# Second attention of a two-layer kernel: which engine sums the first rows, when their parts are loaded, and in what order GpSimd works

## The chip, the cores and the metric

The kernel runs on one core of one Trainium2 chip. The metric is the device time of one execution in microseconds (us), as the median of several runs.

## The reference

Two layers run on x of 16 batches x 128 tokens x 256 values, with a context of 16 x 128 x 64 values. Each layer is an attention and a feed-forward part with residual sums. Only the second and third lines below meet here.

```python
x = x + L0_xattn(layernorm(x), ctx)        # 16 heads, low rank keys
x = x + L0_ffn(layernorm(x))               # 64 experts, top 8, capacity 64
x = x + L1_xattn(layernorm(x), ctx, ctx)   # 32 query heads, 8 key heads, head size 8
x = x + L1_ffn(layernorm(x))               # ternary weights, 832 hidden values
```

## The kernel before, in words

Every engine has an instruction stream of its own, written out by hand in the order in which it runs, and the streams meet in semaphores. A "row" b is one batch: 128 tokens on the 128 partitions, 256 values each, kept in the tile `X[:, b, :]`. VectorE, GpSimd, ScalarE and TensorE work on different rows at a time.

**The end of the experts.** The experts run in 32 jobs of two experts each. GpSimd (function `add`, L1696) adds each job's output, weighted, to one of three tensors in DRAM, `summed[0]` to `summed[2]`, by an indirect DMA; job j goes to `summed[j % 3]`, and the semaphore `added[j % 3]` counts the landings. Each `summed` holds two halves (even and odd experts of a job), and `summed[0]` holds the row of x itself too. So the new row is the sum of six pieces of 256 values.

**The sums.** SyncE's queue loads the six pieces with three DMAs of 256 KB a row (`sums_in`, L389) into the tile `YL`, which has two buffers (u = 0, 1) and lies in the memory of `NV`. It does so after all three `added` semaphores have come in (L406), and from row 2 on after `x2_ready` says that the sum two rows earlier is done, so that the buffer is free. Between these loads it also loads the keys of later rows (`keys_in`, L396). GpSimd's `total` (L1710) makes three additions: 768 values to 768 (L1714), 256 to 256 (L1715), and the last into `X` (L1716), each waiting for the one before, and raises `x2_ready`.

**The second attention, row by row.** For each row VectorE takes mean and variance (`bn_stats` L1181, `bn_aggr` L1187, `veps` L1188). GpSimd's `root` (L1634) makes 1/sqrt by a power, and VectorE normalises into `xq` (L1209). The row is then split into three bfloat16 parts in a tile `Q6`, which is in the memory of `FAB`: casts on VectorE (L1216, L1233) and a subtraction (L1222), and four operations on GpSimd (`queries1`, L1731 to L1743: L1736 twice, L1739, L1742). The last of these, L1742, lets TensorE turn the row round (L716), ScalarE copies it (L1519), and TensorE makes the scores (L734) in four groups j = 0 to 3, of which VectorE takes the maxima (`maxima1`, L1145, 1024 values to 8). The maxima go through a cast (L1204), L1213, L1219 and L1226, TensorE (L743), ScalarE (L1525) and two copies (L1162, L1163) into the exponentials (ScalarE L1535), values (TensorE L767) and outputs (VectorE L1153, L1154), which GpSimd adds to `X` (`add_outputs`, L1725).

**Who leads.** VectorE's turn `attend1(b)` (L1167) takes the groups 1 to 3 of row b+1, the outputs of row b-1, mean, variance and query split of row b+3, and group 0 of row b+2. Its turns are b = -3, -2, and so on. GpSimd's turn `attend1(b)` (L1745) copies the values of row b+1 (L1722), sums row b+5, adds the outputs of row b-1, and makes root and casts of row b+3. Ahead of its turns GpSimd has a start of its own (L1758 to L1766): sums of rows 0 and 1, root and casts of row 0, sum of 2, root and casts of 1, sum of 3, root and casts of 2, sum of 4, and then the turns 0 and 1.

Of the kernel before, what the change touches and what calls it, by code (L numbers as in the profile page):

```python
# [10 lines left out]
ALU = mybir.AluOpType  # L11
# [12 lines left out]
FT = 7  # L24
# [49 lines left out]
def build(nc, x, ctx, fold, gate_t, wgu, wd, w1, w2, consts, out):  # L74
    es = ExitStack()
    with es:
# [3 lines left out]
        def sem(name):  # L80
            return es.enter_context(nc.semaphore(name))
# [86 lines left out]
        YL = NV[:, 0:2 * 2 * NSUM * D].rearrange("p (u q d) -> p u q d", u=2, q=2 * NSUM)  # L168
# [57 lines left out]
        dve_own = sem("dve_own"); act_own = sem("act_own"); pool_own = sem("pool_own")  # L226
# [24 lines left out]
        added = [sem(f"added{q}") for q in range(NSUM)]; zero_ready = sem("zero_ready"); tok_ready = sem("tok_ready"); blank_ready = sem("blank_ready")  # L251
# [4 lines left out]
        ld_w12 = sem("ld_w12"); w2_cleared = sem("w2_cleared"); wsum_ready = sem("wsum_ready")  # L256
# [12 lines left out]
        yl_in = [sem("yl_in0"), sem("yl_in1")]; x2_ready = sem("x2_ready")  # L269
# [31 lines left out]
        def _(sp):  # L301
# [33 lines left out]
            sp.wait_ge(blank_ready, 1)  # L335
# [5 lines left out]
            sp.wait_ge(zero_ready, 1)  # L341
# [64 lines left out]
            for q in range(NSUM):  # L406
                sp.wait_ge(added[q], len(range(q, NPE, NSUM)) * 16)
            for b in range(7):
                sums_in(b, b % 2)
            for b in range(4, B):  # L410
                if b + 3 < B:
                    sums_in(b + 3, (b + 3) % 2)
                keys_in(b)
# [7 lines left out]
        def _(pe):  # L421
# [162 lines left out]
            def route_places(b, u):  # L584
# [3 lines left out]
                if isinstance(b, int) and b == 1:  # L588
                    pe.wait_ge(wsum_ready, 1)
# [309 lines left out]
        def _(dve):  # L899
# [13 lines left out]
            nc.vector.tensor_copy(XG[:, 0, XW:XT], CO[:, C_NONE:C_NONE + 1]).then_inc(blank_ready, 1)  # L913
# [252 lines left out]

            def attend1(b, u):  # L1167
# [67 lines left out]
            for b in range(-3, 2):  # L1235
                attend1(b, b % 2)
# [98 lines left out]
        def _(act):  # L1335
# [21 lines left out]
            pieces = [(w, c, W1F[:, (c * 2 + w) * F1:(c * 2 + w) * F1 + F1]) for c in range(2) for w in range(2)]  # L1357
            pieces += [(2, c, W2F[:, c * FT * D // 2:(c + 1) * FT * D // 2]) for c in range(2)]
# [97 lines left out]
            act.sem_inc(wsum_ready, 1)  # L1456
# [148 lines left out]
        def _(pool):  # L1605
# [266 lines left out]
```

## Time and profile before

| what | value |
|---|---|
| time, median of 3 runs | 688.84 us (687.69 to 692.4) |
| the profiled execution: its own time | 690.99 us |
| the profiled execution: span of the profile | 689.0 us |
| busy in the span: TensorE / VectorE / ScalarE / GpSimd | 80% / 68% / 59% / 53% |
| chain that ended last: TensorE / VectorE / issue / GpSimd / DMA | 36% / 16% / 15% / 12% / 11% |
| sums of the second attention (L1714) in that chain | 3.9% of the span |

The span is what the profiler recorded; 1.99 us of the execution's own time lie around it. The busy shares are means over stages with different limits, so the place of a change must be read from the stage in which it lies: the experts end at about 425 us of the span, the second attention runs from there to about 610 us, and the feed-forward part fills the rest. In the views a line is the line number of the kernel before. PE is TensorE, DVE is VectorE, ACT is ScalarE, POOL is GpSimd, and SPq is SyncE's queue of DMA issues. NV, MID, WOW and FAB are large tiles whose memory several smaller ones share in turn: the sums show as NV<-NV, keys and turned queries as WOW, and the query parts as FAB.

### The profile page before, as it was taken

The numbers are of one execution on the slowest core, as the hardware profiler recorded it, in microseconds if no ns is written. First come the engines' busy times: TensorE is split into PE (matmuls) and PEld (weight loads), VectorE is DVE, ScalarE is ACT, GpSimd is POOL, SyncE is SP. The second block draws the span as 40 slices with busy tenths as digits, with TensorE's granted clock in tenths as the row PEclk, the third lists the DMA queues.
The fourth block names the chain that finished last, engine by engine and source line by source line (L and its number), as shares of the span: only waits on it lengthen the run. The fifth ranks groups of instructions, "written<-read, shape, count | busy, mean of one in ns | idle before, by whom it ended". The sixth has DMA issues, their size and how long they took to land.

```text
span 689.0 us, 13948 instructions
## 1 busy us (share of the span) xinstructions
PE 550.8 (80%) x4162; PEld 384.5 (56%) x4162; DVE 466.8 (68%) x1380; ACT 404.4 (59%) x1092; POOL 364.4 (53%) x478
## 2 busy tenths in 40 slices
PE   5996989999999999674577894177888889968886
PEld 4886677777787777453444452143455445435554
DVE  1145577777777788654235564187999999759995
ACT  1245776886666656423323341036888888858886
POOL 3410136666666666666225686676766664134441
PEclk9997899999999999897679998569999999999999
DMA  9869998212000100079899796525223300000001
GB/s 331 312 201 219 275 380 281 76 58 75 30 28 16 48 14 11 9 186 216 269 279 312 154 156 123 180 93 160 85 90 115 114 23 13 0 1 24 30 30 38
DMA packets 66304, 87.08 MB, mean 126 GB/s; under 512 B 11123, under 2 KB 53773, under 8 KB 66128
## 3 DMA queue, kind: packets, MB, share of 16 engines
q1 hardware_dynamic: 50896, 71.70, 34.0%
q0 software_dynamic: 10752, 9.51, 7.4%
q10 hardware_dynamic: 4608, 5.26, 2.6%
q8 instruction: 26, 0.43, 0.3%
q14 instruction: 22, 0.18, 0.1%
HBM read 53.47 MB, written 48.71 MB: 148 GB/s over the span
## 4 chain that ended last, share of the span: by engine, by line
PE 36%; DVE 16%; issue 15%; POOL 12%; DMA 11%; ACT 8%; SPq 1%; POOLq 1%; DVEq 1%; ACTq 0%
PE PS L512 6%; DMA XG<-sent 5%; PE PS L551 5%; PE PS L563 5%; PE PS L524 4%; POOL NV L1714 4%; PE PS L540 3%; DVE nm L1145 2%; ACT P L1397 2%; PE PS L675 2%; DMA summed<-X 2%; PE PS L690 2%; POOL NV L1715 2%; POOL X L1729 1%; POOL rstd L1637 1%
## 5 line engine op out<-in xcount | busy, mean ns | idle before, releaser
L1653 POOL DMA_INDIRECT sent<-XR,where x128 | 135.7, 1060 | 42.2 <-issue 39.5
L1397 ACT ACTIVATE P<-PS,nmx 128x128 f32<-128x128 f32 x256 | 90.9, 379 | 20.4 <-DVE nmx L962 20.4
L1535 ACT ACTIVATE P<-PS 128x512 f32<-128x512 f32 x128 | 72.6, 598 | 12.3 <-PE PS L752 10.6
L1145 DVE TENSOR_REDUCE nm<-PS 128x8 f32<-128x1024 f32 x64 | 77.7, 1214 | 1.9 <-PE PS L734 1.8
L1702 POOL DMA_INDIRECT summed<-OS,SI x32 | 49.9, 1559 | 42.9 <-issue 22.8
L512 PE MATMUL PS<-xnT,NV 128*128 128x128 f32 x512 | 62.2, 282 | 0.8 <-ACT xnT L1384 0.8
L512 PEld LDWEIGHTS PS<-xnT,NV 128*128 128x128 f32 x512 | 61.1, 198 | 2.7 <-issue 1.0
L563 PE MATMUL PS<-NV,MID 128*128 128x256 f32 x256 | 61.4, 385 | 0.0
L1397 ACT ACTIVATION_READ_ACCUMULATOR P<-PS,nmx 128x1 f32 x256 | 55.6, 217 | 0.0
L1637 POOL TENSOR_TENSOR rstd<-veps,negroot 128x1 f32<-128x1 f32 x48 | 27.6, 576 | 47.4 <-DVE veps L937 41.8
L752 PE MATMUL PS<-WOW 120*128 120x512 bf16 x128 | 47.4, 393 | 5.9 <-ACT P L1535 2.5
L1519 ACT COPY WOW<-PS 96x1024 bf16<-96x1024 bf16 x32 | 31.8, 1001 | 30.9 <-PE PS L716 30.9
L563 PEld LDWEIGHTS PS<-NV,MID 128*128 128x128 f32 x256 | 46.5, 191 | 5.2
L962 DVE TENSOR_REDUCE nmx<-PS 128x4 f32<-128x512 f32 x64 | 40.9, 683 | 11.1 <-PE PS L524 10.8
L540 PE MATMUL PS<-CO,P 128*128 128x128 f32 x256 | 38.2, 288 | 11.9 <-ACT MID L1391 6.4
L734 PE MATMUL PS<-WOW 96*128 96x256 bf16 x256 | 42.0, 291 | 3.8 <-DVE nm L1145 2.6
L1404 ACT COPY MID<-PS 128x512 f32<-128x512 f32 x32 | 18.8, 587 | 40.9 <-PE PS L540 40.9
L524 PEld LDWEIGHTS PS<-KK,MID 64*128 64x128 f32 x512 | 31.9, 192 | 17.3 <-issue 17.1
L1666 POOL TENSOR_TENSOR rstd<-veps,negroot 128x1 f32<-128x1 f32 x16 | 10.1, 634 | 59.4 <-DVE veps L937 59.4
L716 PE MATMUL PS<-identb,FAB 128*96 128x128 bf16 x256 | 21.4, 233 | 25.0 <-POOL FAB L1742 22.6
L551 PE MATMUL PS<-MID,VD 128*64 128x512 f32 x128 | 34.1, 653 | 8.5 <-issue 7.9
L955 DVE TENSOR_TENSOR P<-P,rden 128x1024 f32<-128x1024 f32 x32 | 39.2, 1225 | 1.1
(239 smaller groups left out, 1290.9 us busy)
## 6 DMA issues: line engine op xcount, KB each, us to landing
NV<-summed SPq DMA_DIRECT2D x48, 256.0 KB, 3.2
summed<-YS SPq DMA_DIRECT2D x2, 4224.0 KB, 31.2
sent<-XG SPq DMA_DIRECT2D x1, 5136.0 KB, 31.6
XG<-sent ACTq DMA_DIRECT2D x32, 160.5 KB, 3.6
WOW<-wgu SPq DMA_DIRECT2D x9, 384.0 KB, 6.0
turned<-KKA SPq DMA_DIRECT2D x16, 192.0 KB, 3.0
WOW<-turned SPq DMA_DIRECT2D x16, 192.0 KB, 4.0
WOW<-fold SPq DMA_DIRECT2D x3, 992.0 KB, 15.4
```

The source lines that it names most:

```text
L512: last = mm(bank[4 + q][:, p * 128:p * 128 + 128], N[:, c, q * 4 + p, :], xnT[:, u, c, :], start=(c == 0), stop=(c == 1))
L524: last = mm(bank[q * 2 + par][:, p * 128:p * 128 + 128], qT[64 * par:64 * par + 64, u, q * 4 + p, :], KK[64 * par:64 * par + 64, u, :], st ...
L540: last = nc.tensor.transpose(bank[4 + par][:, p * 128:p * 128 + 128], P[:, u, q * 8 + par * 4 + p, :], identf)
L551: last = mm(bank[4 + q][64 * par:64 * par + 64, :], VD[:, u, :], PT[:, q * 2 + par, :], start=True, stop=True)
L563: last = mm(bank[6][:, 0:D], cT[:, q, p * 128:p * 128 + 128], V[:, q * 4 + p, :], start=(q + p == 0), stop=(q * 4 + p == NP0 - 1))
L734: last = mm(bank[j % 2 * 2 + g // 2][:, g % 2 * 256:g % 2 * 256 + 256], QT[0:KR1, u, j // 2, g, j % 2, :], KT[0:KR1, r, 2 * j:2 * j + 2, : ...
L752: mm(bank[4 + kv % 2], KT[0:KM1, r, kv, :], QT[0:KM1, u, kv // 4, :, kv // 2 % 2, :], start=True, stop=True).then_inc(b_psum, 1)
L1145: nc.vector.tensor_reduce(nm[:, w, j * 8:j * 8 + 8], PS[:, j % 2 * 2:j % 2 * 2 + 2, :].rearrange("p a (k t) -> p (a k) t", t=128), AX.X, A ...
L1397: ins = nc.scalar.activation(P[:, u, h, :], bank[h // 4][:, (h % 4) * 128:(h % 4) * 128 + 128], ACT.Exp, bias=nmx[:, u, h:h + 1], accum_ou ...
L1535: nc.scalar.activation(PE1[:, kv, :], bank[4 + kv % 2], ACT.Exp, scale=SCALE1).then_inc(e_ready, 1)
L1653: nc.gpsimd.indirect_dma_start(sent, bass.IndirectOffsetOnAxis(ap=where[:, r, k:k + 1], axis=0), XR[:, r, :], None, bounds_check=E * CAP - ...
L1702: nc.gpsimd.indirect_dma_start(summed[j % NSUM], bass.IndirectOffsetOnAxis(ap=SI[:, j:j + 1], axis=0), OS[:, j % OUTS, :], None, bounds_ch ...
```

## The change

VectorE gets a `total` of its own and sums rows 0, 1 and 2; GpSimd keeps the sums of rows 3 to 15. Rows 0 and 1 get sum buffers `YF` of their own in the memory of `MID`, with semaphores `yl_first`; rows 2 and 3 are then the first users of `YL` and are loaded without a wait. The loads of rows 0 and 1 go out by sum: those from `summed[2]` after `added[2]`, then those from `summed[0]`, then those from `summed[1]`. On GpSimd the roots and casts of rows 0 to 3 stand ahead of the sums of rows 4 and 5. Three semaphores go away by merging (`blank_ready` into `zero_ready`, `wsum_ready` and `act_own` into `abs_summed`), with the same instructions around them.

```diff
-        YL = NV[:, 0:2 * 2 * NSUM * D].rearrange("p (u q d) -> p u q d", u=2, q=2 * NSUM)
+        YL = [NV[:, u * 2 * NSUM * D:(u + 1) * 2 * NSUM * D].rearrange("p (q d) -> p q d", q=2 * NSUM)
+              for u in range(2)]
+        YF = [MID[:, u * 2 * NSUM * D:(u + 1) * 2 * NSUM * D].rearrange("p (q d) -> p q d", q=2 * NSUM)
+              for u in range(2)]
...
@@ sync
-            def sums_in(b, u):
-
-                since(sp, x2_ready, b - 1)
+            def sum_in(b, q):
+
+                YB, signal = (YF[b], yl_first[b]) if b < 2 else (YL[b % 2], yl_in[b % 2])
+                sp.dma_start(YB[:, 2 * q:2 * q + 2, :], sums[q][b * S:b * S + S, :, :]).then_inc(signal, 16)
+
+            def sums_in(b):
+
+                if b > 3:
+                    sp.wait_ge(x2_ready, b - 1)
                 for q in range(NSUM):
-                    sp.dma_start(YL[:, u, 2 * q:2 * q + 2, :],
-                                 sums[q][b * S:b * S + S, :, :]).then_inc(yl_in[u], 16)
+                    sum_in(b, q)
...
-            for q in range(NSUM):
+            for j in range(NPE - NSUM, NPE):
+                q = j % NSUM
                 sp.wait_ge(added[q], len(range(q, NPE, NSUM)) * 16)
-            for b in range(7):
-                sums_in(b, b % 2)
+                for b in range(2):
+                    sum_in(b, q)
+            for b in range(2, 7):
+                sums_in(b)
...
@@ vector
+            def total(b, Y, signal):
+
+                dve.wait_ge(signal, 16 * NSUM)
+                hold(dve)
+                link(nc.vector.tensor_tensor(Y[:, 0:3, :], Y[:, 0:3, :], Y[:, 3:6, :], ALU.add))
+                link(nc.vector.tensor_tensor(Y[:, 0, :], Y[:, 0, :], Y[:, 1, :], ALU.add))
+                nc.vector.tensor_tensor(X[:, b, :], Y[:, 0, :], Y[:, 2, :], ALU.add).then_inc(x2_ready, 1)
...
-            for b in range(-3, 2):
+            for b in range(-3, -1):
+                total(b + 3, YF[b + 3], yl_first[b + 3])
+                attend1(b, b % 2)
+            total(2, YL[0], yl_in[0])
+            for b in range(-1, 2):
                 attend1(b, b % 2)
...
@@ gpsimd
             values1(0, 0)
-            total(0, 0)
-            for b in range(3):
-                total(b + 1, (b + 1) % 2)
+            for b in range(4):
                 root(b + B, b % 2)
+                if b == 2:
+                    total(3, 1)
+                if b == 3:
+                    values1(1, 1)
                 queries1(b, b % 2)
             total(4, 0)
-            for b in range(2):
-                attend1(b, b % 2)
+            total(5, 1)
+            attend1(1, 1)
```

The orders below name the instructions by their lines in their own kernel, so the numbers after the change are some 10 to 25 higher. GpSimd after its casts of row 2, before the change: L1714 to L1716 is a sum (row 4, then row 5), L1722 the values of row 1, L1637 the root of row 3, and L1736 on are the casts of row 3.

```order
L1714 TENSOR_TENSOR NV<-NV 128x768 [waits yl_in0]
L1715 TENSOR_TENSOR NV<-NV 128x256 [waits pool_own]
L1716 TENSOR_TENSOR X<-NV 128x256 [waits pool_own]
L1722 COPY V<-CT 128x8x8
L1714 TENSOR_TENSOR NV<-NV 128x768 [waits yl_in1]
L1715 TENSOR_TENSOR NV<-NV 128x256 [waits pool_own]
L1716 TENSOR_TENSOR X<-NV 128x256 [waits pool_own]
L1637 TENSOR_TENSOR rstd<-veps,negroot 128x1 [waits var_ready]
L1736 CAST FAB<-xq 128x32x8 [waits xq_ready]
L1736 CAST FAB<-xq 128x32x8
```

GpSimd at the same place after the change: L1659 is the root of row 3, L1758 to L1764 are its casts, L1736 to L1738 the sums of rows 4, 5 and, behind the values, 6.

```order
L1659 TENSOR_TENSOR rstd<-veps,negroot 128x1 [waits var_ready]
L1744 COPY V<-CT 128x8x8
L1758 CAST FAB<-xq 128x32x8 [waits xq_ready]
L1758 CAST FAB<-xq 128x32x8
L1761 CAST FAB<-xq 128x32x8 [waits xr_ready]
L1764 TENSOR_TENSOR FAB<-xq,FAB 128x32x8 [waits xm_ready]
L1736 TENSOR_TENSOR NV<-NV 128x768 [waits yl_in0]
L1737 TENSOR_TENSOR NV<-NV 128x256 [waits pool_own]
L1738 TENSOR_TENSOR X<-NV 128x256 [waits pool_own]
L1736 TENSOR_TENSOR NV<-NV 128x768 [waits yl_in1]
L1737 TENSOR_TENSOR NV<-NV 128x256 [waits pool_own]
L1738 TENSOR_TENSOR X<-NV 128x256 [waits pool_own]
```

The sums of rows 4 and 5 have moved from ahead of row 3's root to behind its casts, and there they stand ahead of row 4's root, together with the sum of row 6, which stood there before too.

VectorE at the end of row 1's split after the change: L1254 is the last cast of row 1, L1184 to L1186 are the sum of row 2, and L1158 is group 1 of the maxima of row 0, which before followed the cast directly.

```order
L1158 TENSOR_REDUCE nm<-PS 128x8 [waits a_psum]
L1254 CAST FAB<-xq 128x32x8 [waits xr_ready]
L1184 TENSOR_TENSOR NV<-NV 128x768 [waits yl_in0]
L1185 TENSOR_TENSOR NV<-NV 128x256 [waits dve_own]
L1186 TENSOR_TENSOR X<-NV 128x256 [waits dve_own]
L1158 TENSOR_REDUCE nm<-PS 128x8 [waits a_psum]
L1202 BN_STATS st<-X 128x6 [waits x2_ready]
L1158 TENSOR_REDUCE nm<-PS 128x8 [waits a_psum]
```

Three additions now stand between row 1's last cast and row 0's maxima.

SyncE's queue, the loads of the pieces of rows 0 to 3 before the change, all behind the three `added` semaphores:

```order
L399 DMA WOW<-turned 96x1024 x3
L393 DMA NV<-summed 128x2x256 [waits added2,added1,added0]
L393 DMA NV<-summed 128x2x256 x5
L393 DMA NV<-summed 128x2x256 [waits x2_ready]
L393 DMA NV<-summed 128x2x256 x2
L393 DMA NV<-summed 128x2x256 [waits x2_ready]
```

And after it:

```order
L409 DMA WOW<-turned 96x1024 x3
L397 DMA MID<-summed 128x2x256 [waits added2]
L397 DMA MID<-summed 128x2x256
L397 DMA MID<-summed 128x2x256 [waits added0]
L397 DMA MID<-summed 128x2x256
L397 DMA MID<-summed 128x2x256 [waits added1]
L397 DMA MID<-summed 128x2x256
L397 DMA NV<-summed 128x2x256 x6
L397 DMA NV<-summed 128x2x256 [waits x2_ready]
```

Each pair of loads of rows 0 and 1 (now in MID) waits for its own sum alone, and the six loads of rows 2 and 3 follow without a wait.

## Rows read from the trace of the kernel before

**Rows 1.** Waits, 430 to 500 us: engine, line, releaser; us in total, times, longest.

```profile
DVE st L1181 <- POOL X L1716: 13.0, 1, 13.0
```

**Rows 2.** Windows: busy time (count) by engine, TensorE clock, DMA share, GB/s.

```profile
core 0: us, PE busy (x) PEld busy (x) DVE busy (x) ACT busy (x) POOL busy (x), PEclk, DMA share, GB/s
...
430.00:435.00 5.00, 0.00 (x0) 0.00 (x0) 0.00 (x0) 0.00 (x0) 0.00 (x0) 0.50 0.86 263
...
470.00:475.00 5.00, 4.71 (x27) 2.39 (x28) 3.69 (x8) 2.19 (x4) 2.90 (x5) 0.66 0.48 158
483.00:560.00 77.00, 68.21 (x553) 38.64 (x551) 72.38 (x169) 64.58 (x106) 53.68 (x82) 1.00 0.30 93
```

**Rows 3.** Chain that ended last, 423 to 436 us: start, us, what.

```profile
424.76 4.53 DMA summed<-OS,SI
...
430.28 4.62 DMA NV<-summed
```

**Rows 4.** Timeline of VectorE, row 0: start, us, line, op, shapes, [idle before].

```profile
438.62 0.43 DVE L1181 BATCH_NORM_STATS2 st<-X 128x6 f32<-128x256 f32 x1 [13.05 <-POOL X L1716]
...
439.41 0.15 DVE L1188 TENSOR_SCALAR veps<-mv 128x1 f32<-128x1 f32 x1
442.40 0.41 DVE L1209 TENSOR_SCALAR xq<-X,mv,rstd 128x256 f32<-128x256 f32 x1 [2.84 <-POOL rstd L1637]
...
443.71 0.37 DVE L1233 CAST FAB<-xq 128x256 bf16<-128x256 f32 x1
```

**Rows 5.** Timeline of GpSimd, same columns.

```profile
435.08 1.79 POOL L1714 TENSOR_TENSOR NV<-NV 128x768 f32<-128x768 f32 x1 [8.44 <-DMA NV<-summed]
...
444.30 0.66 POOL L1742 TENSOR_TENSOR FAB<-xq,FAB 128x256 bf16<-128x256 f32 x1
...
464.53 1.81 POOL L1714 TENSOR_TENSOR NV<-NV 128x768 f32<-128x768 f32 x1
...
472.63 0.67 POOL L1742 TENSOR_TENSOR FAB<-xq,FAB 128x256 bf16<-128x256 f32 x1 [2.10 <-DVE FAB L1233]
```

**Rows 6.** DMA issues, 418 to 485 us: what, queue, count, KB each, median landing.

```profile
NV<-summed SPq DMA_DIRECT2D x27, 256.0 KB, 3.3
```

**Rows 7.** Groups by line, whole span: count, busy us, mean ns of one.

```profile
L1637 POOL TENSOR_TENSOR rstd<-veps,negroot 128x1 f32<-128x1 f32 x48 | 27.6, 576 | 47.4 <-DVE veps L937 41.8 <-DVE veps L1309 4.1 <-ACT KKA L1340 1.5
...
L955 DVE TENSOR_TENSOR P<-P,rden 128x1024 f32<-128x1024 f32 x32 | 39.2, 1225 | 1.1
...
L1222 DVE TENSOR_TENSOR xq<-xq,FAB 128x256 f32<-128x256 f32 x16 | 7.0, 434 | 0.1
```

**Rows 8.** Timeline of VectorE, rows 1 to 4 and later rows.

```profile
448.95 0.41 DVE L1209 TENSOR_SCALAR xq<-X,mv,rstd 128x256 f32<-128x256 f32 x1 [4.02 <-POOL rstd L1637]
...
451.28 0.28 DVE L1233 CAST FAB<-xq 128x256 bf16<-128x256 f32 x1
...
454.27 0.15 DVE L1188 TENSOR_SCALAR veps<-mv 128x1 f32<-128x1 f32 x1
...
456.39 0.41 DVE L1209 TENSOR_SCALAR xq<-X,mv,rstd 128x256 f32<-128x256 f32 x1 [0.58 <-POOL rstd L1637]
...
459.88 0.29 DVE L1233 CAST FAB<-xq 128x256 bf16<-128x256 f32 x1
...
463.00 0.15 DVE L1188 TENSOR_SCALAR veps<-mv 128x1 f32<-128x1 f32 x1
...
464.62 1.76 DVE L1204 CAST M<-nm 128x32 bf16<-128x32 f32 x1
468.57 0.41 DVE L1209 TENSOR_SCALAR xq<-X,mv,rstd 128x256 f32<-128x256 f32 x1 [2.19 <-POOL rstd L1637]
...
479.03 0.41 DVE L1209 TENSOR_SCALAR xq<-X,mv,rstd 128x256 f32<-128x256 f32 x1 [0.18 <-POOL rstd L1637]
...
507.65 0.41 DVE L1209 TENSOR_SCALAR xq<-X,mv,rstd 128x256 f32 x1 [0.36 <-POOL rstd L1637]
...
517.17 0.41 DVE L1209 TENSOR_SCALAR xq<-X,mv,rstd 128x256 f32 x1 [0.31 <-POOL rstd L1637]
```

More of the change, by code:

```diff
@@ L250, in build @@
         hT_ready = sem("hT_ready"); down_psum = sem("down_psum"); os_ready = sem("os_ready")
-        added = [sem(f"added{q}") for q in range(NSUM)]; zero_ready = sem("zero_ready"); tok_ready = sem("tok_ready"); blank_ready = sem("blank_ready")
+        added = [sem(f"added{q}") for q in range(NSUM)]; zero_ready = sem("zero_ready"); tok_ready = sem("tok_ready");
         sum_begun = sem("sum_begun"); idx_ready = sem("idx_ready")
@@ L284, in parts_of @@
                 2).to_broadcast([128, B * 4, n, DH])
+        pieces = [(w, c, W1F[:, (c * 2 + w) * F1:(c * 2 + w) * F1 + F1]) for c in range(2) for w in range(2)]
+        pieces += [(2, c, W2F[:, c * FT * D // 2:(c + 1) * FT * D // 2]) for c in range(2)]
         def hold(eng):
@@ L588, in route_places @@
                 if isinstance(b, int) and b == 1:
-                    pe.wait_ge(wsum_ready, 1)
+                    pe.wait_ge(abs_summed, len(pieces))
                     mm(bank[7][:, D + E:D + E + 6], ones[:, :], wsum[:, :, :].rearrange("p w c -> p (w c)"),
@@ L1355, in a1_of @@
                                bank[p % 2][0:KC, 0:256]).then_inc(fold_a1_out, 1)
-            pieces = [(w, c, W1F[:, (c * 2 + w) * F1:(c * 2 + w) * F1 + F1]) for c in range(2) for w in range(2)]
-            pieces += [(2, c, W2F[:, c * FT * D // 2:(c + 1) * FT * D // 2]) for c in range(2)]
             a1_of(0)
@@ L1368, in weight_sums @@
                     nc.scalar.activation(scratch[:, 0:piece.shape[-1]], piece, ACT.Abs,
-                                         accum_out=wsum[:, w, c:c + 1]).then_inc(act_own, 1)
-                    act.wait_ge(act_own, n + 1)
+                                         accum_out=wsum[:, w, c:c + 1]).then_inc(abs_summed, 1)
+                    act.wait_ge(abs_summed, n + 1)
             def weights_rounded(first):
@@ L1455, in _ @@
             weight_sums(3)
-            act.sem_inc(wsum_ready, 1)
             for b in range(3, 5):
@@ L1710, in total @@
             def total(b, u):
-                pool.wait_ge(yl_in[u], b * (8 * NSUM) + (16 * NSUM - 8 * NSUM * u))
+                pool.wait_ge(yl_in[u], b * (8 * NSUM) - 8 * NSUM * u)
                 hold(pool)
-                ch.link(nc.gpsimd.tensor_tensor(YL[:, u, 0:3, :], YL[:, u, 0:3, :], YL[:, u, 3:6, :], ALU.add))
-                ch.link(nc.gpsimd.tensor_tensor(YL[:, u, 0, :], YL[:, u, 0, :], YL[:, u, 1, :], ALU.add))
-                nc.gpsimd.tensor_tensor(X[:, b, :], YL[:, u, 0, :], YL[:, u, 2, :], ALU.add).then_inc(x2_ready, 1)
+                ch.link(nc.gpsimd.tensor_tensor(YL[u][:, 0:3, :], YL[u][:, 0:3, :], YL[u][:, 3:6, :], ALU.add))
+                ch.link(nc.gpsimd.tensor_tensor(YL[u][:, 0, :], YL[u][:, 0, :], YL[u][:, 1, :], ALU.add))
+                nc.gpsimd.tensor_tensor(X[:, b, :], YL[u][:, 0, :], YL[u][:, 2, :], ALU.add).then_inc(x2_ready, 1)
             def values1(b, u):
```

13 lines of the change are left out of this document (6 added, 7 removed).

## The prediction, as it was put on record

> **What bounds the kernel here.** I read the waits of the stage first. Between the experts and the second attention everything hangs on one row: VectorE waits 13.0 us for GpSimd's first sum [rows 1]. The chain tells why. The last indirect add starts at 424.76 and has landed 4.53 us later, at 429.29; only then do the loads of the six pieces go out, and row 0's last one has landed at 430.28 + 4.62 = 434.90 [rows 3]. The reader is to see a fill, not a loop: its cost is paid once. The timelines show what follows. GpSimd sums row 0 from 435.08 [rows 5], VectorE starts its statistics at 438.62, and though `veps` is done at 439.41 + 0.15, it stands idle for 2.84 us until 442.40, since GpSimd sums row 1 ahead of the root [rows 4]. The same instruction, the normalising L1209, is my clock for the rest: row 1 at 448.95, row 2 at 456.39, row 3 at 468.57, row 4 at 479.03 [rows 8]. Later rows follow 9.52 us apart (507.65 and 517.17), and in that loop L1209 still waits 0.3 us for GpSimd's root each time [rows 8]: GpSimd and VectorE hand the row to each other, and the loop has no slack to take back what is lost, and none to waste what is won. So the question is only how much earlier or later **row 4's L1209** comes, at 479.03 before. TensorE is busy for 68.21 of 77 us in the loop at full clock [rows 2] and isn't what sets it.
>
> **Part 1, the loads.** Four of the six loads of rows 0 and 1 leave up to 4 us earlier, and only the pair from `summed[1]` waits for 429.29. But they don't get a free bus: a load is 256 KB [rows 6], and 430 to 435 us moved only 263 GB/s at a DMA share of 0.86 [rows 2], so four loads take 4.0 us, on engines that the adds and keys are using. Bounds: nothing gained, 434.90; or the last load finds an empty queue. A load takes 3.3 us in the median, which gives 432.6 [rows 6]; most of the loads behind that median had others ahead of them, so I set this bound at 432.0. I take the middle, 433.4, a gain of 1.5 us, with 1.4 on either side.
>
> **Part 2, VectorE's sum.** It isn't in the trace; its nearest rows are an f32 product of 1024 elements, 1225 ns, and a difference of 256, 434 ns [rows 7]: 1.03 ns an element, so 0.96 + 0.43 + 0.43 us, and some 0.14 us for each of three handovers (L1181 ends at 439.05 and L1188 starts at 439.41, with one short instruction between) give 2.24 us. GpSimd's took from 435.08 to 438.62, 3.54 us [rows 4, 5]. Gain for row 0: 1.3 us. Bounds: 1.8 and 3.0 us.
>
> **Part 3, row 0's root** no longer stands behind row 1's sum. From `veps` done, 0.1 us of handover and the root's 0.58 us [rows 7] leave some 0.7 of the 2.84 us idle: gain 2.1. Row 0's L1209 comes at 433.4 + 0.18 + 2.24 + 0.79 + 0.15 + 0.7 = 437.5, 4.9 us earlier.
>
> **Part 4, row 1.** Its distance was 6.55 us. Now VectorE ends L1233 1.68 us after L1209 [rows 4], sums for 2.24, and needs 1.64 more from statistics to L1209: 5.6, and with 0.35 for contention (part 6) 5.9. L1209 at 443.4, 5.5 us earlier.
>
> **Part 5, rows 2 and 3.** Row 2's distance was 7.44, with GpSimd's sum of row 3 in it. VectorE reaches L1233 after 2.33 us, and `veps` of the next row was done 3.14 later, behind two groups of maxima [rows 8]. Now the sum of row 2 stands between, 2.24 and 0.3 of contention: `veps` done at 8.0, root until 8.7, and then GpSimd starts the 768-element sum of row 3. VectorE's cast L1204 came 4.74 us after L1233 in the next row (459.88 to 464.62) and is due here at 9.2 to 9.6, inside that sum. **Here the trace speaks against the change**: at 464.62 this cast of 32 elements took 1.76 us, four times as long as a difference of 256 [rows 7], and ended with the GpSimd sum that had started at 464.53 and ran 1.81 [rows 5, 8]. I price the cast to GpSimd's end, 10.55, and L1209 at 10.6: 454.0, only 2.4 us earlier than before. Row 3's distance was 12.18, in which GpSimd made two sums ahead of the root. Now L1233 comes at 3.49 + 0.5 of contention, `veps` 3.12 after it and the root right behind [rows 8]; L1204 follows at 4.0 + 4.74, L1209 at 9.05 us: 463.05, **5.5 us earlier**.
>
> **Part 6, what the two engines take from each other.** VectorE's 768-element sums of rows 1 and 2 start just where GpSimd wants L1742 (at 444.30, right behind L1233 at 443.71 [rows 4, 5]). Bounds: they don't disturb each other; or each waits for the other in full, 0.7 us for row 1, 0.6 for row 2, and 1.1 in row 2's split beside the end of GpSimd's sum. I took half of each, since rows 8 show one such stall, of a cast, and none of an f32 sum. The Trainium skill, "SBUF — State Buffer", section "SBUF: two separate sides", says that a VectorE operation with two SBUF inputs and a GpSimd one that reads SBUF shut each other out for a whole instruction. The stalled cast agrees; by the rule the full price holds for the sums too.
>
> **Part 7, row 4: the bill.** GpSimd's sums of rows 4 and 5 are only moved. L1742 of row 3 starts 4.06 us after L1209 and ends 0.67 later [rows 5, 8]; before, L1209 of row 4 came 5.73 after that, with values, sum 6, outputs and root between. Now two sums stand in between as well: 2 x 3.4 = 6.8 us. The loads of row 6 also need the sum of row 4 done, 8.1 us after L1209; three issues (1.0) and 3.3 to land [rows 6] make it 12.4, where GpSimd is ready at 11.7: 0.7 us more. Distance 4.73 + 6.8 + 0.7 + 5.73 = 18.0 against 10.46. VectorE has nothing to hide this with: its next group is row 4's own. **L1209 of row 4 at 463.05 + 18.0 = 481.0, 2.0 us later than before**, and from there the loop runs as it did. The merged semaphores keep the same instructions: nothing.
>
> **The sum.** Gains until row 3: 5.5. Lost at row 4: 7.5. The profiled execution took 690.99 us (span 689.0 and 1.99 around it) and becomes 693.0; the same 2.0 us on the median of 688.84 give 690.8.
>
> **Rivals.**
> - *No contention.* The sums disturb nobody and the cast L1204 falls beside the sum of row 3 without a stall: 0.35 + 0.3 + 0.5 + 1.4 = 2.55 us less, so 0.5 us faster, 688.3; with the loads at their early bound 1.9 faster, 686.9. For it: only one stall in the rows. Against: it is in just this pair of instructions.
> - *Full contention*: another 0.35 + 0.3 + 0.6 (row 2's split) = 1.25 us: 692.1. The page named above would have it so.
> - *The loads win nothing*, as the adds of the last jobs are slowed by the loads beside them: 1.5 us more, 692.3.
> - *The slower side, TensorE's clock.* VectorE and TensorE now stand still for 6 to 7 us before row 4's L1209. Between 470 and 475, after a shorter pause, the granted clock was 0.66 in the mean, between its levels of 1.2 and 2.4 GHz [rows 2]. TensorE's loop has 9.52 - 8.4 = 1.1 us of slack a row at full clock; at half clock a row would take some 17 us. If the clock falls in the pause and stays low for most of a row, 4 to 8 us come on top: 697. It decides once the clock is low for over 1 us of work after row 4's L1209. Against: from 483 to 560 it was at its upper level throughout.
> - *The change gives more than I count*: GpSimd's delayed sums are hidden since the loop has slack that I don't see. Then the 5.5 us of row 3 stay: 683.3. The 0.3 us waits of L1209 in every later row [rows 8] speak against it.
>
> **How the numbers follow.** Forecast (half contention, 690.8): 0.40. Full contention 0.18, loads win nothing 0.10, no contention 0.17, clock 0.09, gain kept 0.06. These make 1.00. Adding the bounds of parts 1 and 2 (1.4 and 0.8 on either side, hardly together) to the contention cases gives 686.5 to 694.5; one end of the clock case takes the range to 695.5, and a little of the kept gain to 686.0. About 1% (6.9 us) is what a measurement of this kernel can tell from no change. Only the kept gain at its best, or something unseen, is faster by that: 0.05. Slower by that needs the upper half of the clock case: 0.06. Within 1%: 0.89.
>
> **What would show it.** Right: row 0's L1209 some 5 us after the statistics' old place, so near 437.5; VectorE's 768-element sums near 0.96 us; L1204 of row 0 near 1.4 us long; row 3's L1209 near 463 and row 4's near 481, with VectorE idle for some 6 us before it and three sums on GpSimd in a row; then 9.52 us a row. Wrong: a row 4 earlier than 479, or a loop whose distance differs from 9.52, which would mean that something else than GpSimd's root sets it.

## The result, and the profile after

The changed kernel took 693.27 us in the median of 20 runs (689.8 to 696.34), the kernel before 690.36 in 20 runs (685.43 to 694.18). The medians lie 2.9 us apart. The ratio of the two kernels is given as 1.0049 with a 95% interval of 1.003 to 1.0067, which is 3.4 us (2.1 to 4.6) slower, and I use the ratio from here on; 2.0 us slower was forecast. The profiled execution took 692.55 us with a span of 690.7 us (690.99 and 689.0 before).

**The last add and the loads.** The chain that ended last in the changed kernel, 420 to 436 us; columns are start, us, and what:

```profile
420.24 6.45 DMA summed<-OS,SI
...
426.70 4.00 DMA MID<-summed
...
430.84 0.97 DVE MID L1184
```

Set this beside [rows 3]. The last indirect add started at 420.24 and took 6.45 us to land, not 4.53; the last load of row 0 then took 4.00. So row 0's pieces were there 430.71 - 420.24 = 10.47 us after the add's start, and 434.90 - 424.76 = 10.14 in the kernel before. The early loads won nothing here: four of them had gone out before the add landed, and it landed 1.9 us later after its start than before (e2_loads_late, below, takes them away). The chain goes on with VectorE's first addition.

The experts ended 4.5 us earlier than in the trace before, for which nothing in the change is a reason, and so I don't compare absolute times of the two traces. From here on I count from the start of the last add; a number "at 14.3" is so many us after it, and is a row's start less that of the add.

**Rows 0 and 1.** VectorE's timeline of the changed kernel (start, us, line, operation, shapes, idle time before it and what ended it):

```profile
430.84 0.96 DVE L1184 TENSOR_TENSOR MID<-MID 128x768 f32<-128x768 f32 x1 [9.79 <-DMA MID<-summed]
...
432.86 0.43 DVE L1202 BATCH_NORM_STATS2 st<-X 128x6 f32<-128x256 f32 x1
...
434.50 0.41 DVE L1230 TENSOR_SCALAR xq<-X,mv,rstd 128x256 f32<-128x256 f32 x1 [0.69 <-POOL rstd L1659]
...
436.10 1.14 DVE L1184 TENSOR_TENSOR MID<-MID 128x768 f32<-128x768 f32 x1
437.27 0.77 DVE L1185 TENSOR_TENSOR MID<-MID 128x256 f32<-128x256 f32 x1
...
440.34 0.41 DVE L1230 TENSOR_SCALAR xq<-X,mv,rstd 128x256 f32<-128x256 f32 x1 [0.74 <-POOL rstd L1659]
```

These answer to [rows 4]. VectorE starts its sum 0.13 us after the pieces are there and its statistics 2.02 us later, and waits 0.69 us for the root where it waited 2.84. Row 0's L1230 (L1209 of the kernel before) is at 434.50 - 420.24 = 14.3, before at 17.6. The second sum is slower: 1.14 and 0.77 us instead of 0.96 and 0.42. GpSimd's timeline says why:

```profile
436.40 1.37 POOL L1764 TENSOR_TENSOR FAB<-xq,FAB 128x256 bf16<-128x256 f32 x1
...
443.13 1.21 POOL L1764 TENSOR_TENSOR FAB<-xq,FAB 128x256 bf16<-128x256 f32 x1 [0.92 <-DVE FAB L1254]
...
448.55 1.80 POOL L1736 TENSOR_TENSOR NV<-NV 128x768 f32<-128x768 f32 x1
...
466.24 1.81 POOL L1736 TENSOR_TENSOR NV<-NV 128x768 f32<-128x768 f32 x1
...
469.61 1.81 POOL L1736 TENSOR_TENSOR NV<-NV 128x768 f32<-128x768 f32 x1
...
474.35 1.80 POOL L1736 TENSOR_TENSOR NV<-NV 128x768 f32<-128x768 f32 x1 [1.14 <-DMA NV<-summed]
...
478.39 0.55 POOL L1659 TENSOR_TENSOR rstd<-veps,negroot 128x1 f32<-128x1 f32 x1
```

L1764 took 1.37 us, where L1742 took 0.66 [rows 5]. GpSimd's operation begins at 436.40 and has to wait for VectorE's addition to end at 437.24; VectorE's next one begins at 437.27, waits until 437.77 in turn, and is done 0.27 later. The same happens at 443.13.

**Rows 2 to 5.** VectorE again:

```profile
449.12 1.28 DVE L1225 CAST M<-nm 128x32 bf16<-128x32 f32 x1
450.31 0.40 DVE L1230 TENSOR_SCALAR xq<-X,mv,rstd 128x256 f32<-128x256 f32 x1
...
454.75 0.29 DVE L1254 CAST FAB<-xq 128x256 bf16<-128x256 f32 x1
...
459.95 0.41 DVE L1230 TENSOR_SCALAR xq<-X,mv,rstd 128x256 f32<-128x256 f32 x1
...
479.05 0.41 DVE L1230 TENSOR_SCALAR xq<-X,mv,rstd 128x256 f32<-128x256 f32 x1 [5.58 <-POOL rstd L1659]
...
490.29 0.41 DVE L1230 TENSOR_SCALAR xq<-X,mv,rstd 128x256 f32 x1 [0.19 <-POOL rstd L1659]
```

The cast L1225 took 1.28 us instead of 0.18: it began inside the 768-element sum of row 3 that GpSimd had started at 448.55 and ended with it. Then the three sums of rows 4, 5 and 6 stand one behind the other on GpSimd (466.24, 469.61, 474.35), row 4's root comes at 478.39, and VectorE has been idle for 5.58 us when it starts L1230 at 479.05. Row 4 is at 58.8, before at 54.3 [rows 3, 8]. But row 5 follows 11.24 us later, not 9.52. TensorE's busy time, clock and DMA share in windows around row 4's L1230:

```profile
core 0: us, PE busy (x), PEclk, DMA share, GB/s
470.00:474.00 4.00, 1.83 (x17) 0.90 0.61 197
474.00:478.00 4.00, 1.47 (x8) 0.50 0.80 233
...
482.00:484.00 2.00, 2.00 (x13) 0.50 0.25 87
484.00:486.00 2.00, 2.00 (x10) 0.50 0.00 0
486.00:488.00 2.00, 2.00 (x14) 0.78 0.00 0
```

TensorE's own timeline has two pauses there:

```profile
472.17 0.65 PE L729 MATMUL PS<-identb,FAB 128*96 128x128 bf16 x8 [2.84 <-DVE OA L1167]
...
480.76 0.49 PE L756 MATMUL PS<-identb,M 128*24 128x128 bf16 x3 [5.29 <-DVE M L1247]
```

The granted clock went to its lower level, 1.2 GHz, between 473 and 474, when TensorE had just begun to work again behind a first pause of 2.84 us, and it was low throughout the second, of 5.29. From 480.76 on TensorE works at it, without a gap from 482 on (2.00 of 2.00 us), until between 486 and 488. In the second trace of this kernel the clock fell at the end of the first pause too, was back at its upper level by 480, and fell again near the end of the second pause, between 483 and 484.

### The profile page after: what moved, and what is told of

It reads as the page before. It is cut to its first block, busy times and chain, and to the rows that moved or that the text cites. A ratio compares the mean times of both kernels' runs of the same rounds, so it can differ in the third digit from the quotient of the medians.

```text
span 690.7 us, 13947 instructions
## 1 busy us (share of the span) xinstructions
PE 549.6 (80%) x4162; PEld 382.3 (55%) x4162; DVE 473.9 (69%) x1389; ACT 404.3 (59%) x1092; POOL 356.5 (52%) x469
## 3 DMA queue, kind: packets, MB, share of 16 engines
q0 software_dynamic: 10752, 9.51, 7.4%
## 4 chain that ended last, share of the span: by engine, by line
PE 35%; issue 19%; DVE 17%; DMA 10%; POOL 10%; ACT 8%; DVEq 1%; POOLq 1%; SPq 0%; ACTq 0%
DMA XG<-sent 5%; PE PS L564 5%; PE PS L525 4%; PE PS L576 4%; PE PS L537 4%; PE PS L553 3%; POOL NV L1736 3%; PE PS L688 2%; DVE nm L1158 2%; PE PS L703 2%; DMA P<-fold 2%; DMA turned<-KKA 1%; POOL rstd L1659 1%; POOL X L1751 1%; PE PS L765 1%
## 5 line engine op out<-in xcount | busy, mean ns | idle before, releaser
L1557 ACT ACTIVATE P<-PS 128x512 f32<-128x512 f32 x128 | 72.6, 598 | 16.7 <-PE PS L765 15.0
L1158 DVE TENSOR_REDUCE nm<-PS 128x8 f32<-128x1024 f32 x64 | 77.8, 1215 | 2.9 <-PE PS L747 2.5
L1659 POOL TENSOR_TENSOR rstd<-veps,negroot 128x1 f32<-128x1 f32 x48 | 27.7, 576 | 66.4 <-DVE veps L950 40.8
L525 PE MATMUL PS<-xnT,NV 128*128 128x128 f32 x512 | 60.1, 276 | 0.8 <-ACT xnT L1407 0.8
L525 PEld LDWEIGHTS PS<-xnT,NV 128*128 128x128 f32 x512 | 59.0, 192 | 2.7 <-issue 0.8
L1688 POOL TENSOR_TENSOR rstd<-veps,negroot 128x1 f32<-128x1 f32 x16 | 10.1, 633 | 59.9 <-DVE veps L950 59.9
```

The costliest lines, as they stand in the source:

```text
L525: last = mm(bank[4 + q][:, p * 128:p * 128 + 128], N[:, c, q * 4 + p, :], xnT[:, u, c, :], start=(c == 0), stop=(c == 1))
L1158: nc.vector.tensor_reduce(nm[:, w, j * 8:j * 8 + 8], PS[:, j % 2 * 2:j % 2 * 2 + 2, :].rearrange("p a (k t) -> p (a k) t", t=128), AX.X, A ...
L1557: nc.scalar.activation(PE1[:, kv, :], bank[4 + kv % 2], ACT.Exp, scale=SCALE1).then_inc(e_ready, 1)
```

## The experiments

Each line of this table is one trace, and it is worked out from the timelines: the start of the last indirect add, the time after it at which row 0's pieces were there (by the chain, or, where the chain passed elsewhere, by the start of VectorE's first sum less 0.13), the normalising instruction of rows 0, 3, 4, 5 and 15 after it, and the ratio to the kernel before of the same chip with its interval.

| kernel | add's start | pieces | row 0 | row 3 | row 4 | row 5 | row 15 | ratio |
|---|---|---|---|---|---|---|---|---|
| before | 424.76 | 10.1 | 17.6 | 43.8 | 54.3 | 63.8 | 158.5 | |
| before, again | 426.70 | 10.0 | 17.5 | 43.7 | 54.2 | 63.7 | 158.4 | 1.0009 (0.9984 to 1.0033) |
| changed | 420.24 | 10.5 | 14.3 | 39.7 | 58.8 | 70.1 | 165.1 | 1.0049 (1.003 to 1.0067) |
| changed, again | 425.03 | 10.8 | 14.6 | 39.7 | 58.1 | 69.4 | 164.1 | 1.0066 (1.0049 to 1.0083) |
| e1_order | 422.22 | 9.9 | 13.7 | 42.7 | 53.1 | 62.7 | 157.3 | 0.9963 (0.9936 to 0.999) |
| e2_loads_late | 421.13 | 11.0 | 14.8 | 40.1 | 59.5 | 70.1 | 164.9 | 1.0079 (1.0046 to 1.0112) |
| e3b_before_loads | 423.68 | 9.2 | 16.7 | 42.9 | 52.4 | 61.9 | 156.7 | 0.9974 (0.9953 to 0.9995) |
| e4_one_less | 421.92 | 9.3 | 13.1 | 36.7 | 51.3 | 62.0 | 156.8 | 0.996 (0.9937 to 0.9984) |
| e5_te_busy | 427.34 | 9.3 | 13.1 | 38.3 | 56.6 | 66.1 | 160.8 | 1.0037 (1.0012 to 1.0063) |
| e6_sum4_early | 424.50 | 9.4 | 13.1 | 36.8 | 48.0 | 57.5 | 152.2 | 0.989 (0.9861 to 0.9918) |
| e7_last_add_in_gap | 423.52 | 9.4 | 13.2 | 36.8 | 47.7 | 57.1 | 150.7 | 0.9832 (0.9802 to 0.9862) |
| e10_sum_after_split | 423.43 | 9.3 | 13.1 | 39.6 | 58.0 | 69.2 | 163.8 | 1.0075 (1.0053 to 1.0097) |

My theory after the result was that the loss lies in the order on GpSimd: three sums ahead of row 4's root. The rivals were VectorE's sums with their contention, the loads, and the clock.

**e1_order** puts back one thing: on GpSimd the sums of rows 4 and 5 stand ahead of row 3's root again.

```diff
-            for b in range(4):
+            for b in range(3):
                 root(b + B, b % 2)
                 if b == 2:
                     total(3, 1)
-                if b == 3:
-                    values1(1, 1)
                 queries1(b, b % 2)
             total(4, 0)
-            total(5, 1)
-            attend1(1, 1)
+            for b in range(2):
+                attend1(b, b % 2)
```

> The changed kernel with one part undone: GpSimd's sums of rows 4 and 5 stand again ahead of row 3's root (VectorE still sums rows 0 to 2, the loads still go by sum). I measure from the start of the last indirect add, since the stages before it differ from run to run: row 4's normalising instruction came 54.3 us after it in the kernel before and 58.8 in the changed one. Theory (the three sums in a row ahead of row 4's root are the loss): row 3's comes later, at some 43.3 (39.7 in the changed kernel), but row 4's at 54.0, 5 us earlier than in the changed kernel, and row 5's at 63.5 instead of 70.1; the time is 4 to 6 us under the changed kernel's and within 1 us of the kernel before. Rival (VectorE's sums and the contention are the loss): row 4's stays at 57 or later and the time within 2 us of the changed kernel's.

Row 3 at 42.7, row 4 at 53.1, row 5 at 62.7: row 5 is 7.4 us earlier than in the changed kernel (0.6 of them were there at row 0 already, whose pieces came earlier), and the ratio is 0.9963, faster than the kernel before. VectorE's waits at row 3 and row 4, in its timeline:

```profile
464.87 0.41 DVE L1230 TENSOR_SCALAR xq<-X,mv,rstd 128x256 f32<-128x256 f32 x1 [2.19 <-POOL rstd L1659]
...
475.36 0.42 DVE L1230 TENSOR_SCALAR xq<-X,mv,rstd 128x256 f32<-128x256 f32 x1 [0.17 <-POOL rstd L1659]
```

Row 3 pays 3.5 us for having two sums ahead of its root again (13.13 us behind row 2 instead of 9.64), and row 4 follows after 10.49 us instead of 19.10. The theory holds: without this one edit the change is worth 1.1 us by row 15, and with it the change loses about 6.

**e2_loads_late** puts back the loads alone.

```diff
-            for j in range(NPE - NSUM, NPE):
-                q = j % NSUM
+            for q in range(NSUM):
                 sp.wait_ge(added[q], len(range(q, NPE, NSUM)) * 16)
-                for b in range(2):
-                    sum_in(b, q)
-            for b in range(2, 7):
+            for b in range(7):
                 sums_in(b)
```

> The changed kernel with the loads of rows 0 and 1 put back behind all three sums; buffers, sums and order stay as changed. Theory (the early loads only slow the last add, which took 6.45 us to land instead of 4.53): the last add lands after 4.5 us again, row 0's pieces are there 10.1 us after its start (10.5 in the changed kernel), and row 4's normalising instruction and the time are within 0.7 us of the changed kernel's. Rival (loading by sum does win its 1.5 us): the pieces come at 12, and the time is 1.5 us longer than the changed kernel's.

```profile
421.13 5.01 DMA summed<-OS,SI
...
427.13 5.02 DMA MID<-summed
```

The last add landed after 5.01 us, near the 4.53 and 4.94 of the two traces of before, so it is the early loads that slow it to 6.1 to 6.8 us, where they are kept. But row 0's pieces came at 427.13 + 5.02 - 421.13 = 11.0, between the theory's 10.1 and the rival's 12, so neither held: the early loads slow the add and still win 0.2 to 0.5 us against this kernel. That the pieces come later than in the kernel before may be since rows 2 and 3 need no wait any more: twelve loads go out in one burst instead of six, and row 0's may share the engines with them. No run shows this by itself.

**e3b_before_loads** is the kernel before with the change's loads and buffers; GpSimd sums every row in the old order. (`blank_ready` and `wsum_ready` are merged away here too, as two new semaphores need their room: e3_before_loads, the same kernel without the merging, could not be built and gave no time.)

```diff
-            for q in range(NSUM):
+            for j in range(NPE - NSUM, NPE):
+                q = j % NSUM
                 sp.wait_ge(added[q], len(range(q, NPE, NSUM)) * 16)
+                for b in range(2):
+                    sum_in(b, q)
...
+                Y = YF[b] if isinstance(b, int) and b < 2 else YL[u]
...
-                ch.link(nc.gpsimd.tensor_tensor(YL[:, u, 0:3, :], YL[:, u, 0:3, :], YL[:, u, 3:6, :], ALU.add))
+                ch.link(nc.gpsimd.tensor_tensor(Y[:, 0:3, :], Y[:, 0:3, :], Y[:, 3:6, :], ALU.add))
```

> The kernel before with only the loads changed (and the merged semaphores that make room for the two new ones): rows 0 and 1 have buffers of their own and are loaded by sum, rows 2 and 3 without a wait; GpSimd still makes every sum in the old order. Theory (the loads win nothing here): row 0's pieces are there 10 us after the last add's start, as before (10.1), row 4's normalising instruction comes at 54 to 54.7 (54.3 before), the time within 0.7 us of the kernel before. Rival (by sum they win 0.5 to 1.5 us): pieces at 8.6 to 9.6, row 4 earlier by as much.

The rival was right: the pieces were there at 9.2, 0.9 us earlier, and the time was 1.8 us shorter (0.9974). Another 1 us came at row 4, which followed row 3 by 9.50 instead of 10.46. The windows of TensorE in this kernel and, below it, in the second trace of the kernel before, which I ran for this question:

```profile
467.00:470.00 3.00, 1.74 (x16) 1.00 0.91 304
470.00:473.00 3.00, 2.91 (x23) 1.00 0.07 22
```

```profile
470.00:473.00 3.00, 0.88 (x8) 0.80 0.71 199
473.00:476.00 3.00, 3.00 (x18) 0.63 0.39 138
```

> The kernel before once more, for a second trace of it: pieces at 10.1, row 4's normalising instruction 9.5 to 10.5 us behind row 3's (10.46 in the first trace, with the granted clock low for some 3 us; 9.50 in e3b_before_loads, which has the same order there). If the clock is what differs, 9.5 goes with a clock at its upper level there.

In the kernel before the clock falls at the end of TensorE's pause ahead of row 4 in both traces, and both have 10.46 or 10.47 us there; in e3b_before_loads it stays at 1.00 and the distance is 9.50. (In e1_order it fell too, and the distance is 10.49.) In all three TensorE starts again 1.72 us after row 3's normalising instruction, so the whole difference lies behind its pause, where the clock differs. So the 10.46 us of [rows 8], which I took for GpSimd's work, most likely held 1 us of clock; no run here forces the clock at this place. TensorE's pause was 1.98 us long in e3b_before_loads, and 2.67 and 2.78 in the two traces of the kernel before. What made it shorter is open.

**e4_one_less** changes the order on GpSimd in two ways: row 3 is summed ahead of row 2's root, and a turn sums row b+4, not b+5.

```diff
-                norm, rows, value, back = turn_has(b, 3, 5, 1, -1)
+                norm, rows, value, back = turn_has(b, 3, 4, 1, -1)
...
-                    total(b + 5, 1 - u)
+                    total(b + 4, u)
...
             for b in range(4):
+                if b == 2:
+                    pool.wait_ge(x2_ready, 3)
+                    total(3, 1)
                 root(b + B, b % 2)
-                if b == 2:
-                    total(3, 1)
                 if b == 3:
...
             total(4, 0)
-            total(5, 1)
             attend1(1, 1)
```

> The changed kernel with GpSimd's order put otherwise: it sums row 3 ahead of row 2's root (once VectorE's sum of row 2 is done), and in every turn it sums row b+4 instead of b+5, so that only the sum of row 4, then values, the sum of row 5, outputs and row 4's root follow row 3's casts. Theory (the place of the sums on GpSimd is the whole loss): row 0's cast of the maxima no longer lies beside a GpSimd sum and takes 0.2 us instead of 1.28; row 4's normalising instruction comes 52.6 to 54 us after the last add's start, 5 to 6 us earlier than in the changed kernel, and the time is 0 to 2 us under the kernel before. Rival (summing one row less ahead starves VectorE in the loop): rows more than 9.6 us apart.

The cast took 0.18 us, row 2 followed row 1 by 8.98 us instead of 9.97, and row 4 was at 51.3, even earlier than I thought. Row 5 followed row 4 by 10.72 us, with the granted clock at 0.50 from 472 to 478, and from there rows follow 9.53 us apart. VectorE's waits:

```profile
449.61 0.18 DVE L1225 CAST M<-nm 128x32 bf16<-128x32 f32 x1
...
468.50 0.43 DVE L1202 BATCH_NORM_STATS2 st<-X 128x6 f32<-128x256 f32 x1 [2.77 <-POOL X L1738]
...
473.21 0.41 DVE L1230 TENSOR_SCALAR xq<-X,mv,rstd 128x256 f32<-128x256 f32 x1 [0.58 <-POOL rstd L1659]
```

What is left is a wait of 2.77 us, for the sum of row 4, with row 4's statistics.

**e6_sum4_early** moves that sum, too, into time in which GpSimd is idle.

```diff
                 queries1(b, b % 2)
+                if b == 2:
+                    total(4, 0)
-            total(4, 0)
             attend1(1, 1)
```

> The kernel of e4_one_less with GpSimd's sum of row 4 moved from behind row 3's casts to ahead of row 3's root, where GpSimd was idle for 2.6 us. In e4_one_less VectorE still waited 2.8 us for that sum with row 4's statistics, and row 4 followed row 3 by 14.6 us. Theory (a GpSimd sum costs only where GpSimd has no idle time): row 3's normalising instruction comes 0.8 us later (37.5 us after the last add's start), row 4's 10.5 to 11.5 later, at 48 to 49 instead of 51.3, and the time is 2 to 3 us under that of e4_one_less, 4 to 5 us under the kernel before. Rival (another engine has become the bound of the fill): row 4 stays at 50.5 or later.

Row 4 at 48.0, the time 683.55 us (0.989), 6.2 us less by row 15 than in the kernel before. GpSimd's timeline:

```profile
457.17 1.81 POOL L1736 TENSOR_TENSOR NV<-NV 128x768 f32<-128x768 f32 x1
...
460.54 0.55 POOL L1659 TENSOR_TENSOR rstd<-veps,negroot 128x1 f32<-128x1 f32 x1
...
467.80 1.81 POOL L1736 TENSOR_TENSOR NV<-NV 128x768 f32<-128x768 f32 x1
...
471.87 0.55 POOL L1659 TENSOR_TENSOR rstd<-veps,negroot 128x1 f32<-128x1 f32 x1
```

One sum (467.80) stands between row 3's casts and row 4's root (471.87), and row 3 lost nothing (36.8 against 36.7): its root, at 460.54, came 0.8 us later after the add than in e4_one_less, but VectorE had maxima to take until then. The change's edits together with this order are worth this much, as GpSimd's sums now lie where it waits anyway; what the order alone would give the kernel before, no run shows.

**e5_te_busy** adds matmuls whose results are overwritten to the changed kernel, in TensorE's pause ahead of row 4.

```diff
+                if isinstance(b, int) and b == 1:
+                    pe.wait_ge(a_read, b * 4 + 8)
+                    for n in range(22):
+                        mm(bank[3], identb[:, :], W1[:, 0, 0, 0:512], start=True, stop=True)
                 if rows:
                     turn_maxima(b + 1)
```

> The changed kernel with 22 matmuls of 128x512 in bfloat16 added on TensorE, whose results are overwritten, in the pause ahead of row 4's normalising instruction (they need nothing that comes from it), so that TensorE is at work there for some 4.7 us. Theory (behind that pause the granted clock is at its lower level for some 5 us, and this costs the 1.7 us by which row 5 follows row 4 late, and 0.4 at row 6): row 4's instruction stays 58.8 us after the last add's start, and rows 5 and 6 follow 9.5 to 9.7 us apart instead of 11.24 and 9.92; the time is 2 us under the changed kernel's. Rival (something else delays row 5, such as ScalarE or the sum of row 7): 11 us stays though the clock is at its upper level.

```profile
478.00:482.00 4.00, 3.84 (x21) 0.71 0.78 231
482.00:484.00 2.00, 2.00 (x11) 1.00 0.36 120
...
486.00:488.00 2.00, 1.96 (x17) 1.00 0.51 179
```

```profile
483.97 0.41 DVE L1234 TENSOR_SCALAR xq<-X,mv,rstd 128x256 f32<-128x256 f32 x1 [5.46 <-POOL rstd L1663]
...
493.48 0.41 DVE L1234 TENSOR_SCALAR xq<-X,mv,rstd 128x256 f32 x1 [0.36 <-POOL rstd L1663]
```

Row 4's normalising instruction, here L1234, starts at 483.97. The clock had fallen at the end of a first pause of 2.86 us, much as in the changed kernel, and so is at 0.71 in the mean from 478 to 482; with TensorE at work in the second pause it is at 1.00 from 482 on. Row 5 follows 9.51 us later, row 6 9.52. So the lower clock is the cause of the 11.24. The 2 us that I expected in the time are not shown: the ratio is 1.0037, against 1.0049 and 1.0066 of the changed kernel, within the intervals.

**e10_sum_after_split** takes the contention away by a wait.

```diff
                 dve.wait_ge(signal, 16 * NSUM)
+                if b > 0:
+                    dve.wait_ge(q6_ready, b * 4)
                 hold(dve)
```

> The changed kernel with a wait added: VectorE begins the sums of rows 1 and 2 only when GpSimd has made its last operation on the row before. Theory (the two engines shut each other out for whole instructions): VectorE's three additions take 0.96, 0.43 and 0.43 us in both rows (now 1.14, 0.77, 0.43 and 0.95, 0.78, 0.43) and GpSimd's last operation on the row 0.67 (now 1.37 and 1.21); row 1's normalising instruction comes within 0.3 us of the present distance of 5.84, since the wait costs VectorE what the contention did; the time is within 1 us of the changed kernel's. Rival (the longer times have another cause, such as the loads): they stay above 0.7 and 1.2.

```profile
439.24 0.96 DVE L1186 TENSOR_TENSOR MID<-MID 128x768 f32<-128x768 f32 x1 [1.02 <-POOL FAB L1766]
440.24 0.42 DVE L1187 TENSOR_TENSOR MID<-MID 128x256 f32<-128x256 f32 x1
```

```profile
438.45 0.66 POOL L1766 TENSOR_TENSOR FAB<-xq,FAB 128x256 bf16<-128x256 f32 x1
```

The first two additions of row 1 take 0.96 and 0.42 us, and L1766 (L1742 of the kernel before) 0.66; in row 2 they take 0.96, 0.42 and 0.67. So the longer times were contention. But the wait costs more than it saves: row 1 came 6.40 us after row 0 (5.84), row 2 10.69 after row 1 (9.97), more than I expected.

**e8_after_again** is the changed kernel once more.

> The changed kernel once more, for a second trace of it. In its first trace row 0's pieces were there 10.5 us after the last add's start, while five kernels with the same loads had them at 9.2 to 9.9. Theory (that was one execution's own): pieces at 9.2 to 9.9, row 4's normalising instruction at 57 to 58.5, row 5 still 10.5 to 11.5 us behind it with the granted clock low, the last row's 4 to 6 us later after the last add than in the kernel before (158.5). Rival (it belongs to this kernel): 10.4 or more again.

The pieces were there at 10.8, so the theory of an accident fell; row 4 at 58.1, row 5 11.24 us behind it, row 15 at 164.1. Kernels with the same loads and the same last jobs had 9.2 to 9.9. The difference lies in the last load and not in the add: the load landed after 4.00 and 4.04 us in the changed kernel, and after 2.72 to 3.14 in the six others whose chain shows it, while the add took 6.1 to 6.8 us in all of them. What slows the load is open.

**e7_last_add_in_gap** goes at the loop, from e6_sum4_early: the last of a row's three additions stands behind the third cast, where GpSimd waits for VectorE.

```diff
+                if last is not None:
+                    last_sum(*last)
                 pool.wait_ge(xm_ready, b + 1)
                 hold(pool)
...
-                    total(b + 4, u)
+                    total(b + 4, u, False)
...
-                    queries1(b + 3, 1 - u)
+                    queries1(b + 3, 1 - u, (b + 4, u) if rows else None)
```

> The kernel of e6_sum4_early with, in the turns, the last of a row's three additions on GpSimd moved behind the third cast, where GpSimd waits 2.0 us a row for VectorE's last cast. Theory (in the loop the round between GpSimd and VectorE sets the 9.52 us, with VectorE's own work right behind it at 9.3): rows follow 9.3 to 9.35 us apart and the time is 2 us under that of e6_sum4_early. Rival (the addition in the gap holds up VectorE's copies and casts by as much as it frees on GpSimd): rows stay 9.5 us apart or more.

The time is 679.45 us, a ratio of 0.9832 to the kernel before; it beats both kernels. The timeline of GpSimd in the loop:

```profile
520.01 0.73 POOL L1734 TENSOR_TENSOR X<-NV 128x256 f32 x1
522.04 0.68 POOL L1771 TENSOR_TENSOR FAB<-xq,FAB 128x256 bf16<-128x256 f32 x1 [1.30 <-DVE FAB L1254]
...
526.92 0.55 POOL L1659 TENSOR_TENSOR rstd<-veps,negroot 128x1 f32<-128x1 f32 x1
```

The addition at 520.01 fills 0.73 us of the wait, which is 1.30 us now and was 2.0. Rows follow 9.33 us apart up to row 7 and 9.40 to 9.43 from there to row 12, where 9.52 was the rule: 1.5 us gained by row 15 and not the full 2. So GpSimd's queue did set the loop's 9.52 us, as the prediction had it; what sets the 9.40 is open. The time gained 4.1 us on e6_sum4_early, more than the stage shows; the intervals (0.9861 to 0.9918 and 0.9802 to 0.9862) are too wide to say more.

## Why the prediction was right, and where it wasn't

The forecast was a small loss because what rows 0 to 3 win is less than what row 4 pays, and that is what happened: e1_order, e4_one_less and e6_sum4_early differ from the changed kernel in GpSimd's order alone and shift row 4 by 5.7, 7.5 and 10.8 us, of which 0.6, 1.2 and 1.1 are row 0's earlier pieces. That 2.0 us came out so near the 3.4 measured is in part luck: in the stage itself the changed kernel lost about 6 us, three times the forecast. So each step stands here by itself.

- *Part 1, the loads, failed in size.* I forecast row 0's pieces at 433.4 - 424.76 = 8.6; they came at 10.5 and 10.8 in the changed kernel, which is the rival "the loads win nothing" and 0.4 to 0.7 us beyond its bound of 10.1. The sum of part 1 priced only the loads' own delay, not that of the add itself, which grew from 4.53 and 4.94 to 6.45 and 6.73 us. e3b_before_loads shows that the idea is worth 0.9 us alone, 9.2 against 10.1.
- *Parts 2 and 3 held:* the sum took 2.02 us for 2.24 (the handovers were shorter than priced), the wait for the root 0.69 for 0.7.
- *Part 4:* 5.84 us for 5.9.
- *Part 5:* row 2 came 9.97 us after row 1, 10.6 was forecast. The stall of the cast was there, at 1.28 us; e4_one_less, where no sum lies beside it, has 0.18. Row 3 took 9.64 and 9.34 us for 9.05.
- *Part 6, contention:* I took half the price, 0.35 and 0.3 us for the sums and 0.5 in row 2's split. VectorE's additions took 0.18 + 0.35 = 0.53 us longer in row 1 and 0.36 in row 2, and row 2's last cast came 454.75 - 450.31 = 4.44 us after its L1230, 0.95 more than before. Against full prices of 0.7, 0.6 and 1.1 us that is more than half in each place, and 1.84 of 2.4 us in all. The rule of the Trainium skill ("SBUF — State Buffer", section "SBUF: two separate sides"), that a VectorE operation with two SBUF inputs and a GpSimd operation that reads SBUF shut each other out for a whole instruction, is borne out: here an addition waited out GpSimd's operation, and GpSimd's waited out an addition, and e10_sum_after_split made both vanish. The stalled cast, which the prediction brought as its witness, has one input; the additions are the case that this rule is about.
- *Part 7 held within 1.1 us:* 19.10 and 18.38 us for 18.0. Its terms missed to both sides. L1764 of row 3 began 5.66 and 5.04 us after the row's L1230, not 4.06; the wait for the loads of row 6 was 1.14 and 1.00 us for 0.7; and the 0.83 us that GpSimd waits in the kernel before for VectorE's outputs, between sum 6 and the root, are in the 5.73 us that I carried over, and were gone. Row 4 lay 4.5 us (3.9 in the second pair of traces) behind its old place after the add, 2.5 more than the forecast 2.0, and 1.8 of these are part 1 (10.47 for 8.64).
- *The step "from there the loop runs as it did" was wrong.* Row 5 took 11.24 us in both traces, 1.7 more, as TensorE came out of the pause at the lower clock. I had this as a rival with a chance of 0.09 and a price of 4 to 8 us; e5_te_busy shows the cause. The changed kernel's traces, e2_loads_late, e4_one_less and e10_sum_after_split all have it (10.67 to 11.24 us); it costs 1.2 to 2.1 us. My price was too high, since the clock was back by 488, within the same row.
- *A slip:* the prediction's last paragraph puts row 0's L1209 "some 5 us after the statistics' old place". The 437.5 beside it is meant, 4.9 us ahead of L1209's own old place of 442.40.

By row 15 the changed kernel was 6.6 and 5.7 us behind in the traces, and by the ratios 3.4 us (4.6 in the second measurement, interval 1.0049 to 1.0083). Part of the difference lies behind row 15: from its normalising instruction to the end of the span the changed kernel took 105.4 and 105.6 us, and the kernel before 105.8 and 106.4. The rest would lie ahead of the last add, whose start spreads from 420.2 to 427.3 us over the twelve traces. Two traces of the kernel before (424.8 and 426.7) are too few to say whether the change has a part in it; this stays open.

## What to carry to other kernels

Work that is taken off one engine's queue is won only if what is left there stands where that engine waits; ask of every moved instruction which later root, load or buffer now stands behind it, and price a fill to its last step, not to its first. A pause on TensorE can have a second price behind it, in the clock. And when stages before the change vary by more than the change is worth, count from an event at its edge: the two traces of the changed kernel then agreed to 1 us, where their spans differed by 4.

## What was not expected of the hardware

The granted clock fell between 473 and 474, behind a pause of only 2.84 us on TensorE, and was back only in the window from 486 to 488, with TensorE at work since 480.8. It fell ahead of row 4 in both traces of the kernel before too, at the end of pauses of 2.67 and 2.78 us, and there row 4 followed row 3 by 1 us more than in e3b_before_loads, where the pause was 1.98 us and the clock stayed up. Four loads of 256 KB issued beside an indirect add lengthened its landing from 4.5 to 5.0 us to 6.1 to 6.8.
